# Fifth and sixth x in quarters on SyncE's queue, and z of the fourth sequence ahead of the sixth x, in a grouped float32 GEMM

### What does this kernel compute?

```
x: (32, 128, 2048) f32;  cond: 32 numbers of 0..15;  adapter: 32 numbers of 3..7
x = x + einsum('bct,bcd->bdt', x, W0[cond])        # W0: (16, 128, 128)
x = x + einsum('bsi,boi->bso', x, W1[adapter])     # W1: (8, 2048, 2048)
```

### Which lines change?

In SyncE's program the four quarters of x(4) now stand between the ramp and W(1,0), and the four quarters of x(5) between W(1,0) and W(1,1); W(1,2) and W(1,3) follow, and the loop over groups begins with group 2. x(4) waits, quarter by quarter, for the turned quarters of the ramp; x(5) for the turned halves of x(4). ScalarE no longer loads x(4) and x(5), nor waits for the whole ramp ahead of its first `take_z`; it begins to load at x(6). VectorE turns x(4) and x(5) in four quarters instead of two halves. ScalarE's `take_x(5)` and GpSimd's `x_rest(5)` move behind `take_z(3)` and `z_rest(3)`.

```
@@ sync: behind the ramp
             sp.wait_ge(tables_made, 2)
-            with sp.Fori(1, count_groups(sp)) as q:
+            row1 = of_group(sp, ROW, 1, rows.shape[0] - NC)
+            for i in range(AHEAD):
+                b = by_step(sp, SEQ, RAMP + i, B - 1)
+                for m in range(PIECES):
+                    if i == 0:
+                        sp.wait_ge(xq_turned, (PIECES - 1) * RAMP + m + 1)
+                    else:
+                        sp.wait_ge(x_turned, 2 * (RAMP + i - 1) + m // 2 + 1)
+                    load_x_quarter(m, m, b)
+                load_piece(1, i, row1)
+            for m in range(AHEAD, PIECES):
+                load_piece(1, m, row1)
+            with sp.Fori(2, count_groups(sp)) as q:
@@ gpsimd
             z_rest(2)
-            x_rest(5, 1)
             add_eye(1, 2)
             a_rest(3, 1)
             z_rest(3)
+            x_rest(5, 1)
             add_eye(0, 3)
             a_rest(4, 0)
@@ scalar
-            act.sem_inc(x_loaded, RAMP * QUAD * DMA)
+            act.sem_inc(x_loaded, (RAMP + AHEAD) * QUAD * DMA)
...
-            act.wait_ge(xq_turned, PIECES * RAMP)
-            load_x(4)
             take_z(0, 0)
             take_x(4, 0)
-            load_x(5)
             take_out(0, 0, None)
             take_a(1, 1)
...
             take_z(2, 2)
-            take_x(5, 1)
-            load_x(6)
             act.wait_ge(a_split, 3)
             load_a(4, 0)
             take_out(2, 0, 1)
             take_a(3, 1)
             act.wait_ge(out_made, 3)
             take_z(3, 3)
+            take_x(5, 1)
+            load_x(6)
@@ vector
+            def turn_x_by_quarters(i):
+
+                for m in range(PIECES):
+                    dve.wait_ge(xq_loaded[m], (PIECES + i + 1) * (QUAD * DMA))
+                    if i == 0:
+                        dve.wait_ge(xq_split, (PIECES - 1) * RAMP + m + 1)
+                    else:
+                        dve.wait_ge(x_split, 2 * (RAMP + i - 1) + m // 2 + 1)
+                    part = slice(m * XQ, (m + 1) * XQ)
+                    turned = nc.vector.transpose(x_turn[:, part].rearrange("p (k a c) -> p k a c", a=QUAD, c=SQ),
+                                                 x_nat[:, part].rearrange("p (a k c) -> p k a c", a=QUAD, c=SQ))
+                    if m % 2 == 1:
+                        turned.then_inc(x_turned, 1)
...
-                turn_x(2, 2, fresh=True)
+                turn_x_by_quarters(0)
                 prepare(1, 1, eye, 0)
-                turn_x(3, 2)
+                turn_x_by_quarters(1)
                 prepare(1, 1, eye, 1)
```

More of the change, by code:

```diff
@@ L50 @@
 RAMP = 4
+AHEAD = 2
 XQ = T // PIECES
@@ L199, in load_x_quarter @@
             def load_x_quarter(m, s, b):
-                if m > 0:
-                    sp.wait_ge(xq_turned, (m - 1) * RAMP + s + 1)
                 for j in range(QUAD):
@@ L217, in _ @@
                 for s in range(RAMP):
+                    if m > 0:
+                        sp.wait_ge(xq_turned, (m - 1) * RAMP + s + 1)
                     load_x_quarter(m, s, seqs[s])
             sp.wait_ge(tables_made, 2)
-            with sp.Fori(1, count_groups(sp)) as q:
+            row1 = of_group(sp, ROW, 1, rows.shape[0] - NC)
[11 more added lines that the diff above has]
+            with sp.Fori(2, count_groups(sp)) as q:
                 row = of_group(sp, ROW, q, rows.shape[0] - NC)
@@ L550, in turn, with turn_x @@
                 return nc.vector.transpose(turned[:, r0:r1], nat[:, r0:r1])
-            def turn_x(t, ahead, fresh=False):
+            def turn_x_by_quarters(i):
[10 more added lines that the diff above has]
+                        turned.then_inc(x_turned, 1)
+            def turn_x(t, ahead):
                 dve.wait_ge(x_loaded, t * (QUAD * DMA) + (ahead + 1) * (QUAD * DMA))
@@ L556, in turn_x @@
                     blocks = slice(h * KB // 2, (h + 1) * KB // 2)
[L557 to L560, removed]
+                    dve.wait_ge(x_split, t * 2 + (2 * ahead - 1 + h))
                     nc.vector.transpose(x_turn[:].rearrange("p (k a c) -> p k a c", a=QUAD, c=SQ)[:, blocks],
```

### Where does the old version spend its time?

The page is one execution under the profiler, slowest core; times in us unless marked ns, Lnnn a source line. Parts: engine busy times, 40 slices in busy tenths (PEclk is TensorE's granted clock), DMA queues, the critical chain, the costliest instruction groups (busy, mean ns, idle before and its releaser), DMA issues.

```text
span 1528.7 us, 28816 instructions
## 1 busy us (share of the span) xinstructions
PE 1494.1 (98%) x6534; PEld 1231.5 (81%) x6535; DVE 1018.4 (67%) x637; ACT 512.9 (34%) x786; POOL 1082.0 (71%) x659
## 2 busy tenths in 40 slices
PE   5889999999999999999999999999999999999998
PEld 4668888888888888888888888888888888888887
DVE  6582879849592397794957257977768528797521
ACT  2333333333333333333333333333333333333332
POOL 4577778767685687776777578777777667787653
PEclk9979999999999999999999999999999999999999
DMA  7886899989795599897979469989788858998543
GB/s 157 171 188 145 186 188 198 182 179 191 163 206 130 130 202 181 175 202 171 200 160 205 114 153 201 189 181 204 164 186 177 168 119 177 188 204 180 126 110 86
DMA packets 287461, 261.33 MB, mean 171 GB/s; under 512 B 18648, under 2 KB 207064, under 8 KB 287448
## 3 DMA queue, kind: packets, MB, share of 16 engines
q10 hardware_dynamic: 108864, 173.06, 49.5%
q1 hardware_dynamic: 178584, 88.12, 32.6%
HBM read 227.56 MB, written 33.55 MB: 171 GB/s over the span
## 4 chain that ended last, share of the span: by engine, by line
PE 93%; SPq 2%; POOL 1%; DMA 1%; issue 1%; DVE 0%; ACT 0%; ACTq 0%; DVEq 0%
PE z_ps L686 29%; PE z_ps L687 29%; PE z_ps L695 29%; PE out_ps L707 2%; PE out_ps L704 2%; PE out_ps L705 2%; SPq L205 1%; POOL x_low L251 1%; DMA x_nat<-in_x 1%; SPq L196 0%; POOL z_low L257 0%; DMA w_nat<-in_L_cond_weight 0%; DMA ids_row<-in_itok_B 0%; SPq L213 0%; ACT z_high L333 0%
## 5 line engine op out<-in xcount | busy, mean ns | idle before, releaser
L686 PE MATMUL z_ps<-w_high,x_high 128*128 x1984 | 775.9, 391 | 8.1 <-ACT x_high L326 6.5
L687 PE MATMUL z_ps<-w_low,x_high 128*128 x1984 | 775.4, 391 | 0.0
L251 POOL TENSOR_TENSOR x_low<-x_turn,x_high 128x1024 fp32r<-128x1024 f32 x248 | 627.7, 2552 | 16.9 <-ACT x_high L326 16.6
L561 DVE STREAM_TRANSPOSE x_turn<-x_nat 128x1024 f32<-128x1024 f32 x250 | 295.7, 1220 | 454.3 <-DMA x_nat<-in_x 454.1
L695 PE MATMUL z_ps<-w_high,x_low 128*128 x1984 | 469.8, 389 | 0.0
L686 PEld LDWEIGHTS z_ps<-w_high,x_high 128*128 128x128 f32 x1984 | 374.9, 189 | 86.8 <-issue 8.8
L687 PEld LDWEIGHTS z_ps<-w_low,x_high 128*128 128x128 f32 x1984 | 374.8, 189 | 77.9
L695 PEld LDWEIGHTS z_ps<-w_high,x_low 128*128 128x128 f32 x1984 | 372.5, 188 | 77.2
L257 POOL TENSOR_TENSOR z_low<-z_raw,z_high 128x512 fp32r<-128x512 f32 x127 | 167.6, 1320 | 238.7 <-ACT z_high L333 238.7
L341 ACT ACTIVATE out_sb<-out_ps 128x512 f32<-128x512 f32 x128 | 76.5, 597 | 618.6 <-PE out_ps L707 616.6
L326 ACT ACTIVATE x_high<-x_turn 128x1024 fp32r<-128x1024 f32 x248 | 251.5, 1061 | 21.8 <-DVE x_turn L561 20.5
(11 more groups left out here) (92 smaller groups left out, 297.6 us busy)
## 6 DMA issues: line engine op xcount, KB each, us to landing
x_nat<-in_x ACTq DMA_DIRECT2D x500, 256.0 KB, 5.2
w_nat<-in_L_cond_weight SPq DMA_DIRECT2D x320, 256.0 KB, 7.7
out<-out_sb ACTq DMA_DIRECT2D x128, 256.0 KB, 5.7
a_full<-in_L_cond_weights ACTq DMA_DIRECT2D x128, 64.0 KB, 5.5
x_nat<-in_x SPq DMA_DIRECT2D x64, 64.0 KB, 3.0
ids_row<-in_itok_B SPq DMA_DIRECT2D x1, 16.0 KB, 3.0
cond_i<-in_itok_B SPq DMA_DIRECT2D x1, 0.5 KB
expert_i<-in_itok_B SPq DMA_DIRECT2D x1, 0.5 KB
```

Source lines behind the costliest of these rows:

```text
L251: nc.gpsimd.tensor_tensor(x_low[s][:, half], x_turn[:, half], x_high[s][:, half], ALU.subtract)\
L561: nc.vector.transpose(x_turn[:].rearrange("p (k a c) -> p k a c", a=QUAD, c=SQ)[:, blocks], x_nat[:].rearrange("p (a k c) -> p k a c", a=Q ...
L686: nc.tensor.matmul(z_ps[s][:], xs, w_high[:, ds(at + k * NC, NC)], start=(k == 0), stop=False)
L687: nc.tensor.matmul(z_ps[s][:], xs, w_low[:, ds(at + k * NC, NC)], start=False, stop=False)
```

### What were the times without the change?

| | |
|---|---|
| median of 3 runs | 1530.03 us (1529.52 to 1530.66) |
| the profiled execution | 1530.53 us, of which the span from first to last instruction is 1528.7 us |
| TensorE busy | 98% of the span, mean granted clock 0.992 |
| VectorE, GpSimd, ScalarE busy | 67%, 71%, 34% |
| DMA | 171 GB/s over the span |
| chain that ended last | TensorE 93%, SyncE's queue 2%, GpSimd 1%, DMA 1% |

### What was predicted before the run?

TensorE was taken to lose 22.9 us between the ramp and step 6 to gaps and half clock. The terms left 6.4 lost, a gain of 16.5, of which 16 was taken off: 1514.0 us, range 1508.0 to 1521.0.

### What happened to the run time?

New time over old: 0.9890, so faster.

The changed kernel takes 1513.89 us (median of 4 runs, 1512.45 to 1514.90) against 1530.28 us before: a ratio of 0.9890, interval 0.9878 to 0.9903, 16.4 us less. The forecast was 1514.0. The profiled execution took 1514.39 us, its span is 1512.6, 16.1 less than before. Two later sets of runs of the same kernel, which stand with the last experiment, gave 1512.87 and 1512.86 us, 17.7 and 17.2 less than the kernel before in their rounds.

A forecast was written before the change was run, and what follows sets the result against it.

The forecast's parts named there:

- x(4) on SyncE's queue: Ahead of step 4: x(4)'s quarters land in time, the 6.50 us wait goes and the clock stays at 2.4 GHz.
- by_a(1), by_a(2): TensorE's waits there: 0.4 and 0.7 us in the first (headed 0.9 instead of 4.2), 0.3 in the second.
- by_a(3): TensorE's wait there is 0.6 us, with 1.5 allowed for W0 of step 3; x(5)'s low halves no longer stand ahead.
- Ahead of the loop: Between by_a(3) and step 5: TensorE's idle time of 1.56 us is kept as before; step 5 starts at 81.7.
- x(5) and W: Ahead of step 5: W(1,0) lands at 68.3, x(5) is rounded near 80, in time for 81.7.
- x(6): Ahead of step 6: x(6) is late by 1.8 us; step 6 starts at 95.6 instead of 112.46.
- x(7): Ahead of step 7: x(7) and later cost 0 to 1 us, 0.5 taken.
- Sum: Over the seam: 22.9 us lost before, 6.4 now; gain 16.5, 16 taken off, giving 1514.0 us.
- All is covered: Rival: x(6) lands in time and by_a waits vanish; 20.3 us gained, 1509.7 (1508 to 1512); chance 0.17.
- The quarters don't help: Rival: x(4)'s DMAs are held up, step 4 still starts at 71.6; 1527 to 1530 us; chance 0.04.
- VectorE and DMA hold the pace: Rival: W(1,1) comes late and x(7) is turned hardly earlier than 108.53; 1516 to 1521 us; chance 0.24.
- The clock stays down: Rival: short waits drop TensorE to 1.2 GHz and keep it there; slower, 1542 us for steps 4 to 6; chance 0.03.

The follow-up runs named there:

- the last experiment: Changed kernel with x(6) whole on SyncE's queue between W(1,1) and W(1,2): 1512.83 us, then 1512.02 beside the changed kernel's 1512.86.
- the loads alone: Changed kernel with the order of ScalarE and GpSimd as before, x(5) rounded and split ahead of z of step 3: 1520.68 us.
- the order alone: Kernel before, loads unmoved, with ScalarE's rounding of x(5) and GpSimd's low halves of x(5) behind z of step 3: 1524.32 us, ratio 0.9957.
- the whole loads: Changed kernel with x(4) and x(5) loaded whole, four DMAs of 256 KB each, at the same place on SyncE's queue: 1516.18 us.
- only x(4) in quarters: Changed kernel with x(5) whole on ScalarE's queue behind the rounding of x(4), and W(1,1) right after W(1,0): 1514.69 us.
- W ahead of x: Changed kernel with each W piece ahead of its x on SyncE's queue: 1514.35 us.
- x(5) behind z(1): Changed kernel with x(5) whole on ScalarE's queue, issued behind z of step 1: 1515.41 us; with x(6) whole on SyncE's queue too: 1515.67 us.

### Why was the prediction right, step by step?

- **x(4) on SyncE's queue.** Right. Quarters 1 and 3 were to be there at 58.8 and 62.9 and were turned from 58.41 and 62.45. No gap ahead of step 4, clock 1.00 from 65 to 82.
- **by_a(1), by_a(2).** 1.1 and 0.3 in the forecast's sum (the heading of its paragraph says 0.9, its two waits add up to 1.1), 0.67 and 0.31 measured.
- **by_a(3).** 0.6 forecast, none measured. The second gap before is rightly laid to x(5)'s low halves, but they held z(3) up on ScalarE first, through the identity for step 3; with the loads early ScalarE itself would have stood in front of x(5), which the prediction does not say. The allowance of 1.5 us for W0 of step 3 was not needed; GpSimd had it at 73.24. The experiments with x(5) on ScalarE's queue show where it would have been.
- **Ahead of the loop.** The 1.56 carried over from before was 0.66. This term was mis-sized: behind a wait in `by_a(3)` the gap is long (1.32 in the kernel with the loads alone), without one it was anything from none (the order alone, the whole loads) to 1.05 (only x(4) in quarters).
- **x(5) and W.** x(5) was rounded in time, and W(1,0) came at 68.2 (forecast 68.3). W(1,1) came at 81.7, some 3 us later than the pattern of W(1,0) gives, and just inside the 82 that was to be a sign of being wrong. SyncE issued it at 73.28 instead of 70.9, since x(5)'s sixteen issues began 0.7 us later than forecast and took 9.47 us instead of 8.01, and it took 8.5 us instead of 7.3 (7.2 and 7.3 in the two later profiles). VectorE took the delay, not TensorE.
- **x(6).** A wait of 1.8 us was forecast and 1.78 measured, with both ends 1.4 us early: TensorE arrived at 92.4 instead of 93.8, step 6 began at 94.22 instead of 95.6. Two more profiles show that this agreement was luck: x(6) was turned at 88.46 and 89.43 there, without a wait. From its first issue to its turn it took 13.1 us in the first profile and 10.9 and 11.1 in the others; the forecast took 12.5, and those two lie nearer to its lower bound, 10.7 with no wait.
- **x(7).** 0.5 forecast, no wait for x(7) measured; it was turned at 102.38 in time for 107.95. In its place step 6 took 13.73 us instead of 11.56, 2.2 more: the spell of half clock that the sum had only in a rival, and a short wait of 0.1 us in `by_a(5)` that it had not at all.
- **Sum.** Lost behind the ramp up to step 7: before, 22.9 us; after, 107.95 - 65.24 = 42.7 less 159 matmuls of 11.56 / 51 us each, 36.0, which leaves 6.7 (forecast 6.4). Five terms came out smaller, by 0.4 in `by_a(1)`, 0.6 in `by_a(3)`, 0.9 ahead of the loop, and 0.5 each for `by_a(4)` and x(7), 2.9 in all. Against them stand 2.2 lost in step 6 and 1.1 that the trace lists as no wait: it counts idle time from the end of a matmul, 0.39 us after its start, where an unbroken stream starts the next after 0.227, and the first matmul behind a gap takes a little longer. So the sum was closer than its parts, and that too is luck.
- **The rivals.** "All is covered" (1508 to 1512) holds for one run of the twelve of the changed kernel, the second profile's 1511.26, and for none of its three medians; the other eleven lie in the forecast's 1512 to 1516. "The quarters don't help" is refuted by x(4) turned quarter by quarter, and by the kernel that loads x(4) whole, 2 to 3 us slower. "VectorE and DMA hold the pace" did not happen: x(7) was turned 6.2 us earlier than before. "The clock stays down" did not happen; the one spell, in the first profile, was over within step 6.

The Trainium skill's rule (DMA: Bandwidth & Descriptors, section "Issuing engines are not separate DMA queues") says that another issuing engine saves issue time only. The runs agree in the size: x(5)'s move to SyncE's queue is worth no more than a microsecond or two, and its four issues had taken ScalarE 1.79 us. They leave the "only" in doubt: behind x(5) on one queue W0 of step 3 took 10.3 us to land, with x(5) on the other queue 3.6.

### What carries over to other kernels?

Where a pipeline has a ramp and then a steady loop, count the idle time at the seam and ask for each queue what stands in it ahead of the first piece that the loop needs; here an order of loads and an order of two engines, each worth under 10 us alone, added up to 16. An engine that waits for data of the next step, or works on it, holds back everything of this step that is queued behind; put the next step's work behind what is due first. Before a wait of a microsecond or two is mended, look at a second profile of the same kernel: it may not be there.

### What did the runs show of the hardware?

- Short waits did not bring TensorE's clock down in these runs, some longer ones did. Waits of 0.19, 0.48, 0.31 and 0.66 us between 67 and 81 us left it at 1.00 (2.4 GHz), and so did 0.77 and 0.50 in `by_a(5)` of the second profile. The mean from 65 to 95 us was 0.94 with 1.48 and 0.62 us within two microseconds (only x(4) in quarters, where 1.05 follows), 0.89 with 2.39 and 1.45 (W ahead of x) and with 1.26 and 3.00 (whole loads), and 0.83 with 5.25 and 1.32 (the loads alone). Behind the single 1.78 us ahead of step 6 it was 0.89 from 95 to 110.
- x(6), one load of 1 MB beside other loads, was there for VectorE 13.1, 10.9 and 11.1 us after its first issue in three profiled executions of the same kernel (turned at 91.65, 88.46 and 89.43), a spread of 2.2 us on a program whose total varies by 0.2%.
- A load of 64 KB (W0) issued right behind 1 MB of x in the same queue landed after 10.3 and 10.5 us (behind x(5), in the two kernels with x(5) behind z(1)) and after 11.1, 8.5 and 8.7 (behind x(6), in the changed kernel). The same loads with that 1 MB in the other queue landed after 3.6 to 3.8 (three profiles of the changed kernel) and after 4.4 and 4.8. That the order in the queue is the cause is inferred.
